# A two-layer language tower: token counts through TensorE, and attention, layer norm and routing in one loop

**Profiler page.** How to read it: one execution, slowest core, us unless ns; L and a number is a source line. 1 busy time by engine, 2 the same in 40 slices (tenths; PEclk the granted TensorE clock), 3 DMA queues, 4 the chain that set the end, 5 groups by cost and what they waited for, 6 DMA issues and landing times. The chain is left out here.

```text
span 1245.6 us, 28296 instructions
## 1 busy us (share of the span) xinstructions
PE 995.2 (80%) x6425; PEld 862.9 (69%) x6425; DVE 993.4 (80%) x2849; ACT 653.0 (52%) x1824; POOL 815.3 (65%) x1162
## 2 busy tenths in 40 slices
PE   0048866699997112599999999999999999996887
PEld 0013645689997001578899999999999999996565
DVE  3353888467777676289999999999999999997897
ACT  1035220155554123177777777777777777773443
POOL 0030110367773775189999999999999999996353
PEclk9999955599999555599999999999999999998899
DMA  5251110499996344000000000000000000000233
GB/s 133 90 151 52 38 35 0 150 328 339 328 345 226 98 131 131 7 18 21 21 17 16 22 16 16 19 19 16 16 22 17 16 19 19 16 16 5 68 95 107
DMA packets 86447, 99.67 MB, mean 80 GB/s; under 512 B 9570, under 2 KB 70860, under 8 KB 85868
## 3 DMA queue, kind: packets, MB, share of 16 engines
q1 hardware_dynamic: 81612, 89.44, 22.4%
q0 software_dynamic: 4800, 9.84, 3.2%
HBM read 29.76 MB, written 24.90 MB: 44 GB/s over the span
## 5 line engine op out<-in xcount | busy, mean ns | idle before, releaser
L1487 DVE SCALAR_TENSOR_TENSOR late<-bank,tap_col,late 128x255 f32<-128x255 f32 (+2 forms) x384 | 154.9, 473 | 0.0
L520 POOL DMA_INDIRECT early<-xd,slot_row x82 | 79.1, 965 | 81.3 <-DVE slot_row L1341 62.4
L1477 DVE SCALAR_TENSOR_TENSOR late<-bank,tap_col,late 128x255 f32<-128x255 f32 (+2 forms) x192 | 92.1, 480 | 13.2 <-ACT late L1125 8.6
L601 POOL TENSOR_TENSOR late<-late 128x512 f32<-128x512 f32 x64 | 81.9, 1280 | 6.8 <-DVE late L1532 3.9
L520 POOL DMA_INDIRECT early<-yd,pos_u x68 | 64.4, 948 | 29.6 <-issue 17.4
L781 PE MATMUL bank<-ident,early 128*128 128x128 f32 x34 | 15.6, 460 | 80.9 <-ACT xT L1064 66.1
L756 PE MATMUL bank<-down_w,early 128*128 128x128 f32 x656 | 79.6, 275 | 0.0
L1041 ACT ACTIVATE early<-bank,up_w 128x256 f32<-128x256 f32 x164 | 68.7, 474 | 19.4 <-PE bank L746 19.4
L756 PEld LDWEIGHTS bank<-down_w,early 128*128 128x128 f32 x656 | 76.5, 192 | 0.0
L643 POOL TENSOR_TENSOR late<-arena,trib_bc 128x512 f32<-128x512 f32 x32 | 42.9, 1344 | 49.9 <-DVE late L1574 47.1
L746 PE MATMUL bank<-x_hi,up_w 128*128 128x256 f32 x328 | 70.1, 296 | 2.4 <-DMA up_w<-arena 2.4
(11 more groups left out here) (286 smaller groups left out, 3511.2 us busy)
## 6 DMA issues: line engine op xcount, KB each, us to landing
up_w<-arena SPq DMA_DIRECT2D x41, 514.0 KB
down_w<-arena SPq DMA_DIRECT2D x41, 448.0 KB, 4.6
out<-late SPq DMA_DIRECT2D x32, 256.0 KB, 2.3
rows_r<-sd SPq DMA_DIRECT2D x64, 102.0 KB
yd<-early SPq DMA_DIRECT2D x41, 128.0 KB, 4.3
arena<-in_x SPq DMA_DIRECT2D x8, 544.0 KB
sd<-up_w SPq DMA_DIRECT2D x34, 128.0 KB, 1.8
late<-late SPq DMA_DIRECT2D x64, 64.0 KB, 1.9
```

Of the source, the lines that this page charges most:

```text
L520: g.indirect_dma_start(out=dst, out_offset=None, in_=src, in_offset=bass.IndirectOffsetOnAxis(ap=rows, axis=0)).then_inc(S[sem], 16)
L601: g.tensor_tensor(gated, y[:, s], zs[:, s], ALU.mult).then_inc(S["k_gt"], 1)
L1477: v.scalar_tensor_tensor(out=acc[:, s, 2, j:T], in0=P_BC[:, 0:T - j], scalar=tap_col[:, 2, TAPS - 1 - j:TAPS - j], in1=acc[:, s, 2, j:T], ...
L1487: v.scalar_tensor_tensor(out=acc[:, s, n, j:T], in0=P_X[:, n * T:(n + 1) * T - j], scalar=tap_col[:, n, TAPS - 1 - j:TAPS - j], in1=acc[:, ...
```

**Timings so far.**

| | us |
|---|---|
| median of 3 runs | 1244.65 (1244.36 to 1245.69) |
| the profiled execution's own time | 1247.58 |
| its span | 1245.6 |
| VectorE busy in the span | 993.4 (80%) |
| TensorE busy in the span | 995.2 (80%) |

**Computes.**

```
h = emb[x]                                     # 64 x 256 x 128
u = layernorm(h)
h = h + softmax(tanh((u A) u^T)) u             # attention, no mask
n = layernorm(h)
logits = n router;  the 2 best of 8 experts; gates = softmax of these 2
h = h + sum over experts of gate * layernorm_e(n + relu(n w1_e + b1_e) w2_e + b2_e)
h = h + mamba2(layernorm(h));  h = h + mlp(layernorm(h)) with lower-triangular weights
```

**Change tried.** The part before the ranks is rebuilt; the ranks, their inverse and all behind them stay.

- Ids are loaded once, 64 x 256 on 64 partitions (`tok_i`), and cast to the rounded format (`tok_r`). TensorE multiplies a broadcast column of a unit matrix (`sel_r`) with them, which puts one sequence's ids on 68 partitions of PSUM. VectorE compares two sequences at once out of PSUM, 32 times. The first 40 sequences are summed by ScalarE with an accumulator, the last 24 by VectorE in one instruction.
- The weight transposes stand between pair 24 and pair 25 of these products.
- Attention and routing are one loop over the 16 groups, written out without a hardware loop. VectorE works from embeddings less their mean (`embc`), since the attended rows have mean zero: `crows` are the centred rows. GpSimd squares them and adds the mean again for `h1rows`, VectorE sums the squares over each row (four numbers per partition), ScalarE takes the root, and VectorE scales to `xrows`. Both are stored from rings of four, TensorE transposes `xrows`, and the logits of all rows gather in one bank.
- The choice is made over all 34 tiles at once: maximum, equality, first index by a falling ramp (`rev8`), then again with the chosen one lowered.

```diff
-        TOKB = 8
-        TOKN = 4
-        tok = arena[0:V, 2 * E * F:2 * E * F + TOKN * TOKB * T].bitcast(I32).rearrange(
-            "p (n b t) -> p n b t", n=TOKN, b=TOKB)
+        tok_r = x_hi[0:B, 0, :]
+        sel_r = x_hi[0:B, 1, 0:B]
...
+        embc = take([V, D])
...
+        spare = down_w[0:V, :, :].rearrange("v q w -> v (q w)")[:, 0:7 * GA * D].rearrange("v (q j d) -> v q j d", q=7, j=GA)
+        h1rows, crows = spare[:, 0:4], spare[:, 4:7]
...
+        csq = take([V, 2, GA, D])
+        xrows = take([V, 4, GA, D])
+        unused = csq.rearrange("v s j d -> v (s j d)").rearrange("v (n t) -> v n t", t=T)
...
+        COUNT_DVE = B // 2 - 12
+        COUNT_ACT = range(COUNT_DVE)
...
+            sp.dma_start(tok_i, x).then_inc(S["tok_ld"], 16)
             att = [(emb_sb[:, :], emb), (attn_sb[:, :], attn_w)]
             for dst, src in att:
                 sp.dma_start(dst, src).then_inc(S["ld_att"], 16)
-            for n in range(TOKN):
-                sp.dma_start(tok[:, n], bc_rows(x[n * TOKB:(n + 1) * TOKB, :], V)).then_inc(S[f"tok_ld{n}"], 16)
...
-            for n in range(TOKN, B // TOKB):
-                sp.wait_ge(S["tok_used"], n - TOKN + 1)
...
-            def attention_sp(m, r, valid):
-                k = 2 * m + r
...
+            for k in range(B // GA + 1):
+                q, p = k % 4, (k - 1) % 4
+                if k < B // GA:
+                    sp.wait_ge(S["at_h"], k + 1)
+                    sp.dma_start(hd.rearrange("(b v) d -> v b d", v=V)[:, k * GA:(k + 1) * GA, :], h1rows[:, q]).then_inc(S[f"row_st{q}"], 16)
+                if k >= 1:
+                    sp.wait_ge(S["at_x"], k)
+                    sp.dma_start(xd.rearrange("(b v) d -> v b d", v=V)[:, (k - 1) * GA:k * GA, :], xrows[:, p]).then_inc(S[f"row_st{p}"], 16)
             def expert_weights(m, r, k):
...
-            def routing_pool(m, r, valid):
-                k = 2 * m + r
...
+            pool.wait_ge(S["e_ln"], 1)
+            for k in range(B // GA):
+                q, s, c = k % 4, k % 2, k % 3
+                pool.wait_ge(S["at_c"], k + 1)
+                wait_past(pool, "at_ss", k - 1)
+                g.tensor_tensor(csq[:, s], crows[:, c], crows[:, c], ALU.mult).then_inc(S["at_sq"], 1)
+                wait_past(pool, f"row_st{q}", 32 * (k // 4))
+                g.tensor_tensor(h1rows[:, q].rearrange("v j d -> v (j d)"), crows[:, c].rearrange("v j d -> v (j d)"),
+                                stat[0:V, 6:7].to_broadcast([V, GA * D]), ALU.add).then_inc(S["at_h"], 1)
...
+            pe.wait_ge(S["tok_r"], 1)
+            for n in range(B // 2):
+                wait_past(pe, "tok_used", n - 3)
+                for b in range(2 * n, 2 * n + 2):
+                    last = mm(bank[4 + n % 4][0:V, (b % 2) * T:(b % 2 + 1) * T], sel_r[:, b:b + 1].to_broadcast([B, V]), tok_r, start=True, stop=True)
+                last.then_inc(S["tok_b"], 1)
+                if n == 23:
+                    pe.wait_ge(S["ld_rout"], 16 * N_ROUT)
+                    for c in range(4):
+                        last = t.transpose(bank[0][:, c * P:(c + 1) * P], win_rows[:, c, :], ident[:, :])
+                    last.then_inc(S["w_tr"], 1)
...
             pe.wait_ge(S["e_exp"], 1)
             pe.wait_ge(S["e_cnt"], 1)
+            pe.wait_ge(S["e_cnta"], 2 * COUNT_DVE)
+            pe.wait_ge(S["tok_used"], B // 2)
             mm(bank[4][0:V, 0:B], expT[:, :], counts[:, :], start=True, stop=True).then_inc(S["e_den"], 1)
-            pe.wait_ge(S["w_trc"], 3)
-            def attention_pe(m, r, valid):
-                k = 2 * m + r
-                if valid(0):
+            def logits_of(k):
+                pe.wait_ge(S["at_s"], k + 1)
+                for n in range(k * GA * V // P, (k + 1) * GA * V // P):
+                    last = mm(bank[0][:, n * E:(n + 1) * E], hT[:, n * P:(n + 1) * P], router_sb[:, :], start=True, stop=True)
+                last.then_inc(S["r_lg"], 1)
+            for k in range(B // GA + 4):
+                if k < B // GA:
                     pe.wait_ge(S["at_w"], k + 1)
-                    wait_past(pe, "at_h", k - 1)
-                    mm(bank[r][0:V, :], expT[:, :], weighted[:, r].rearrange("p j d -> p (j d)"),
+                    wait_past(pe, "at_c", k - 1)
+                    mm(bank[5 + k % 2][0:V, :], expT[:, :], weighted[:, k % 2].rearrange("p j d -> p (j d)"),
                        start=True, stop=True).then_inc(S["at_num"], 1)
-                if valid(1):
-                    pe.wait_ge(S["at_h"], k)
-                    wait_past(pe, "at_s", k - 2)
+                if 0 <= k - 3 < B // GA:
+                    pe.wait_ge(S["at_x"], k - 2)
+                    wait_past(pe, "at_s", k - 4)
                     for j in range(GA):
-                        last = t.transpose(bank[3 - r][:, j * V:(j + 1) * V], h1rows[:, 1 - r, j, :], ident[0:V, 0:V])
+                        last = t.transpose(bank[(3, 7)[(k - 3) % 2]][:, j * V:(j + 1) * V], xrows[:, (k - 3) % 4, j, :], ident[0:V, 0:V])
                     last.then_inc(S["at_t"], 1)
-            rolling(pe, attention_pe, B // GA, 2, 1)
-            pe.wait_ge(S["at_s"], B // GA)
...
+                if k >= 4:
+                    if k == 4:
+                        pe.wait_ge(S["w_trc"], 3)
+                    logits_of(k - 4)
...
+            for n in COUNT_ACT:
+                act.wait_ge(S["tok_used"], n + 1)
+                for b in range(2 * n, 2 * n + 2):
+                    wait_past(act, "e_cnta", b - 3)
+                    a.activation(unused[:, b % 4, :], onehot[:, b, :], ACT.Copy, accum_out=counts[:, b:b + 1]).then_inc(S["e_cnta"], 1)
             act.wait_ge(S["e_cnt"], 1)
-            act.wait_ge(S["e_rden"], 1)
-            def attention_act(m, r, valid):
-                k = 2 * m + r
-                if valid(0):
+            act.wait_ge(S["e_cnta"], 2 * COUNT_DVE)
+            for k in range(B // GA + 3):
+                if k < B // GA:
                     wait_past(act, "at_num", k - 1)
                     for j in range(GA):
-                        last = a.activation(weighted[:, r, j, :], lne[:, :], ACT.Copy, scale=counts[:, bass.ds(k * GA + j, 1)])
+                        last = a.activation(weighted[:, k % 2, j, :], lne[:, :], ACT.Copy, scale=counts[:, k * GA + j:k * GA + j + 1])
                     last.then_inc(S["at_w"], 1)
-                if valid(2):
-                    act.wait_ge(S["at_t"], k - 1)
...
+                if 0 <= k - 1 < B // GA:
+                    act.wait_ge(S["at_ss"], k)
+                    a.activation(sdv_h[:, (k - 1) % 4, :], ssq[:, (k - 1) % 4, :], ACT.Sqrt, bias=eps_ln[0:V, :], scale=1.0 / D).then_inc(S["at_sd"], 1)
+                if k >= 3:
+                    act.wait_ge(S["at_t"], k - 2)
+                    a.copy(hT[:, (k - 3) * GA * V:(k - 2) * GA * V], bank[(3, 7)[(k - 3) % 2]][:, 0:GA * V]).then_inc(S["at_s"], 1)
...
-            dve.wait_ge(S["const_ok"], 14)
-            for n in range(B // TOKB):
...
+            dve.wait_ge(S["const_ok"], 16)
+            dve.wait_ge(S["tok_ld"], 16)
+            v.tensor_copy(tok_r, tok_i).then_inc(S["tok_r"], 1)
+            for n in range(B // 2):
+                dve.wait_ge(S["tok_b"], n + 1)
+                v.tensor_scalar(onehot[:, 2 * n:2 * n + 2, :].rearrange("v b t -> v (b t)"), bank[4 + n % 4][0:V, :], vocab[:, :], None,
+                                ALU.is_equal).then_inc(S["tok_used"], 1)
+            dve.wait_ge(S["tok_used"], B // 2)
+            v.tensor_reduce(counts[:, 2 * COUNT_DVE:B], onehot[:, 2 * COUNT_DVE:B, :], AX.X, ALU.add).then_inc(S["e_cnt"], 1)
+            dve.wait_ge(S["e_den"], 1)
+            v.reciprocal(rden[:, :], bank[4][0:V, 0:B]).then_inc(S["e_rden"], 1)
...
-            dve.wait_ge(S["e_den"], 1)
-            v.reciprocal(rden[:, :], bank[4][0:V, 0:B]).then_inc(S["e_rden"], 1)
             dve.wait_ge(S["e_rden"], 1)
-            def attention_dve(m, r, valid):
-                k = 2 * m + r
-                if valid(0):
+            for k in range(B // GA + 2):
+                if k < B // GA:
                     dve.wait_ge(S["at_num"], k + 1)
-                    wait_past(dve, "at_t", k - 1)
-                    wait_past(dve, f"row_st{r}", 16 * m)
+                    wait_past(dve, "at_h", k - 2)
+                    wait_past(dve, "at_x", k - 2)
                     for j in range(GA):
-                        last = v.scalar_tensor_tensor(out=h1rows[:, r, j, :], in0=bank[r][0:V, j * D:(j + 1) * D],
-                                                      scalar=rden[:, bass.ds(k * GA + j, 1)],
...
+                        last = v.scalar_tensor_tensor(out=crows[:, k % 3, j, :], in0=bank[5 + k % 2][0:V, j * D:(j + 1) * D],
+                                                      scalar=rden[:, k * GA + j:k * GA + j + 1], in1=embc[:, :], op0=ALU.mult, op1=ALU.add)
+                    last.then_inc(S["at_c"], 1)
+                if k >= 2:
```

(26 more changed lines are left out.)

152 lines of the change are left out of this document (33 added, 119 removed).

**Estimate beforehand.** Stages follow one another with no engine filled; the mask comes 48.8 us earlier (37.6 before attention, 8.6 attention and routing, 2.6 choice), so 1247.58 becomes 1198.8, less 2.9 to the median: 1196 us, range 1184 to 1206.

**Effect.** The edit saved 4.1% of the run time.

The changed kernel takes 1193.84 us (median of 4 runs, 1191.84 to 1198.53) against 1245.17 us of the kernel before on the same chip (4 runs, 1244.36 to 1246.69): 51.3 us less, a ratio of 0.9592 with a 95% interval of 0.9562 to 0.9622. The forecast was 1196. The profiled run of the changed kernel took 1191.84 us with a span of 1190.1.

The account below looks back on a forecast made before the run.

Parts of the forecast that it names:

- the closed loop: Attention loop: scaling, product, rows, sum, root, copy and next scaling wait in a circle, 5.9 us a group; 68%.
- rows 2: Attention loop: VectorE's rows of group 2 start at 47.2 us, thirteen turns before rows 15 at 123.9.
- A compare out of PSUM: Token stage: VectorE compares 512 elements 32 times, 0.60 us each, 19.2 us in all.
- The stand at the weights: Token stage: VectorE stands 2.5 us (1.5 to 3) while TensorE transposes the weights behind product 24.
- the rival at 13%: Token stage: the weight list lands near 30 us, and all behind it slips by 8, giving 1204 us; 13%.
- First scaling at 36.4: Start of attention: ScalarE scales group 0's table at 36.4 us in place of 74.0, 37.6 us earlier.
- the second rival: Attention loop: not closed, groups overlap, TensorE's work sets 3.5 us a group, giving 1165 us; 5%.
- The tail: Behind rows 15: rows, squares, sum, root, scaling, transposes, copy and last logits take 8.7 us, to 132.6.
- The rival's price: Attention loop: TensorE's clock rises, each product record 0.47 us shorter, a turn 5.0 us, giving 1184 us; 8%.
- this rival (3%): Expert stage: waits for a load or store now later than the ranks, so the gain is lost; 1225 to 1245; 3%.
- the stores: Attention loop: stores over 17 us would lose the gain; at 20 us turns near 11 us, 1262 us; 3%.
- GpSimd as cover: Attention loop: GpSimd's two operations, at most 1.3 us each, stay hidden; uncovered they cost 2.6 us a turn.

Follow-up runs that it names:

- the split: Changed kernel with ScalarE summing 58 sequences in place of 40 and VectorE the last 6 in place of 24: 1188.02 us.
- the ring through the root cut at either of two places: Changed kernel with ScalarE's root one group later, 1169.25 us; separately, with VectorE's sums of squares ahead of the rows, 1172.23 us.
- the lead: Changed kernel with ScalarE scaling the table of group k+1 ahead of the root of k-1 and copy of k-3: 1157.64 us.
- the kernel kept busy: Changed kernel with five more unread TensorE products of 128 columns behind each group's logits: 1194.41 us.

**Why the prediction was right.**

The forecast of 1196 us is 2.2 above the median, and its mechanism, the closed loop, is the one that the experiments show. That the sum comes so near is in part luck: the mask came 3.4 us before the forecast, which is 1.4 too little for the first stage against 0.5 too much up to rows 2, 3.9 for the thirteen turns and 0.4 behind them. Step by step:

- **First one-hot at 8.0**: it was at 8.29.
- **A compare out of PSUM**: priced from its neighbours at 0.68 us, every 0.60; it takes 0.737 and comes every 0.66. Over 32 that is 1.9 us too little, the largest miss of this stage.
- **The stand at the weights**: 2.5 forecast, 1.62 measured. The transposes took the 2.9 us taken from the earlier trace rows, and the list had landed before them. VectorE was 1.9 us behind TensorE when they began (22.22, and its compares ran on to 24.18). Late weights, the rival at 13%, did not come: nothing waits for the list past 22.2 us.
- **ScalarE's sums**: 0.42 forecast, 0.40 measured, hidden. What I did not draw from this is that ScalarE was then idle 12.6 us beside VectorE's last sum of 6.55 us (6.5 forecast), and that the split was worth 4.9 us.
- **First scaling at 36.4**: at 37.77, from the misses above.
- **The closed loop**: the mechanism is shown by three edits. With the ring whole a turn is 5.62 us, with the ring through the root cut at either of two places 4.08, with both rings cut by the lead 3.1. The turn itself was mis-sized by 0.28: of my terms scaling to product was 1.42 and is 1.33, the rows to the sum 1.17 and 1.13, the sum 0.69 and 0.68 to the root; the root and its copy 0.56 and 0.47, product to rows 2.05 and 2.01. Why each came out shorter than its row of before was not tested. The 13 turns from rows 2 to rows 15 took 72.8 us and not 76.7 (twelve of them 5.62, the first 5.34), 3.9 us in favour of the kernel. They more than cancel the 0.9 by which rows 2 were late (48.10, forecast 47.2), and rows 15 start at 120.89 where I had 123.9.
- **What the ring is not**: the sum of the engines' work. With the loop open, 3.1 us a turn decide, not 3.5 as the second rival had it; I had added TensorE's transposes and logits as if they did not overlap.
- **The tail** of 8.7 us from the start of rows 15 to the logits was 8.4. **The choice** of 6.3 was 6.2, its operations 0.47 us apart, as in the earlier trace rows.
- **The mask** at 135.5, forecast 138.9: 52.2 us earlier, not 48.8. The forecast took this off the profiled run and then the distance to the median, 1195.9; with the true 52.2 it would have been 1192.5, and the median is 1193.84. Two misses, in the mask and in the scatter of the long stages behind it, partly cancel.
- **The clock**: products stayed at 1.06 us, as reckoned from the earlier trace rows. I had the ranks at 0.50 of the clock as before; the clock now prints 1.00 there, and they take 45.3 us all the same. The rival's price, 0.94 us a turn less at the full clock, was 1.2 in the two fastest turns of the kernel kept busy.
- **The experts move with the mask**: the first expert product came 51.9 us earlier, so this rival (3%) didn't come either. Nor did the stores: no group of VectorE waits for one any more, where 20.5 us were lost in the earlier trace rows.
- **GpSimd as cover**: I priced its two operations at 1.3 us at most; they took 1.04 and 1.48, and the square made VectorE's multiplication stand for 0.4 us in 14 of 16 turns. I had not foreseen that the two engines exclude each other; in this loop it is hidden, since the multiplication lies beside ScalarE's part of the ring.

**What to carry to other kernels.**

When all engines of a loop are idle for a third or more of each turn and each waits for the next, write down for every engine what is queued behind its wait: the turn is the longest ring through these queues, not the longest engine. Issuing the first operation of the next turn one step earlier, with buffers that are already there, can be worth more than a rebuilding of the whole loop (36 us of 1194 here, where the rebuilt attention, routing and choice gave 13.4 behind the new counts), and cutting one ring shows the next, so look for the cut that all rings share. A split between two engines is set by when each is done, not by the share each has: the one that idles beside the other's last instruction should have more of it.
